# Sixteen full expert tiles of the first three batches run beside the last batch's chain

## The diff under test

- The experts are sorted by the number of rows that the first three batches give them, and expert weights go to slots 0 to 7 in this order; loads take the expert's number from a register. Sixteen full tiles of these rows get a first table, worked out on VectorE beside the last batch's sixth and seventh pair of heads; the rest of the rows, those of the last batch among them, gets a second table.
- The steps of the last batch (output projection, statistics, gate, routing, scatter) stand between the steps of tiles 0 to 12, and the splitting of slots 1 to 7 in tiles 0 to 13, two of the four pieces of a slot in each.
- The output tensor itself is the accumulator. The bias of the attention's output is added by a product on TensorE, where GpSimd added it to the residual.
- The two halves of a tile's second product go to one stretch of PSUM in three products of 256 columns (two of 512 and 256 before), the first buffer for the turned rows and that for the hidden parts are single.

```diff
-SPARE = TILES - 2 * TT
+EARLY = 16
+LATER = TILES - EARLY
...
+def slots_for(t):
+
+    return next((s for s in range(1, E) if t < -(-17 * s // 8)), E) if t < EARLY else E
...
+    def load(self, eng, slot, expert, i):
...
+            src = self.fc1[bass.ds(expert * D + i * P, P), :]
...
+    def add_rows(self, pool, t):
+        pool.wait_ge(self.y_done, t + 1)
+        pool.indirect_dma_start(self.T["acc"], bass.IndirectOffsetOnAxis(ap=self.x_token[:, t % X_RING], axis=0),
+                                self.y_out[:, t % Y_RING], None, compute_op=ALU.add).then_inc(self.row_added, 16)
...
+    def split(self, dve, t, half):
+        dve.wait_ge(self.gelu_done, 2 * t + half + 1)
+        if t >= 1:
+            dve.wait_ge(self.hid_used, 2 * (t - 1) + half + 1)
...
+    def y(self, dve, t):
+        e, dst = self.owner_of(dve, t), self.y_out[:, t % Y_RING]
+        if t == 0:
+            dve.wait_ge(self.b2_in, 16)
+        dve.wait_ge(self.hid_used, 2 * t + 2)
+        if t >= Y_RING:
+            dve.wait_ge(self.row_added, (t - Y_RING + 1) * 16)
+        dve.scalar_tensor_tensor(out=dst, in0=self.ps[:, self.Y_BANK + t % 2, 0:D], scalar=1 / F_SCALE,
+                                 in1=self.b2_all[:, bass.ds(e * D, D)], op0=ALU.mult, op1=ALU.add).then_inc(self.y_half_done, 1)
+        dve.wait_ge(self.y_half_done, t + 1)
+        dve.tensor_scalar(dst, dst, self.x_in[:, t % X_RING, bass.ds(e + MIX_AT, 1)], None, ALU.mult).then_inc(self.y_done, 1)
+
...
+    def fc1_ready(self, pe, t):
+        pe.wait_ge(self.x_lo_done, t + 1)
+        if t <= EARLY:
+            pe.wait_ge(self.W.lo_done, slots_for(t) * PIECES)
...
+    def fc2_part(self, pe, t, at, half, f):
+
+        c, w = slice(f * P, (f + 1) * P), self.W.w2[:, bass.ds(at + w2_at(0, half * 4 + f), 2 * D)]
+        out = self.ps[:, self.Y_BANK + t % 2, 0:D]
+        pe.matmul(out, self.hid_hi[:, half, c], w[:, 0:D], start=half == 0 and f == 0, stop=False, skip_group_check=True)
+        pe.matmul(out, self.hid_hi[:, half, c], w[:, D:2 * D], start=False, stop=False, skip_group_check=True)
+        return pe.matmul(out, self.hid_lo[:, half, c], w[:, 0:D], start=False, stop=half == 1 and f == 3, skip_group_check=True)
...
+    def half_tile(self, pe, t, half, at, at_next):
+
+        if at_next is not None and half == 0:
+            self.fc1_ready(pe, t + 1)
+        pe.wait_ge(self.hid_done, 2 * t + half + 1)
+        for f in range(4):
+            if at_next is not None:
+                h = self.fc1_part(pe, t + 1, at_next, half, f)
+            used = self.fc2_part(pe, t, at, half, f)
+        if at_next is not None:
+            h.then_inc(self.h_ready, 1)
+        used.then_inc(self.hid_used, 1)
...
+    SCATTER_AT = 9
+    GATE_TURN, LOGITS, GAP_EXP, RANKS, PLACE = (4, 5), 6, 7, 8, 9
+    STEP = {"logits": ((4, 3), (3, 6)), "top": ((5, 0), (4, 0)), "index": ((5, 1), (4, 1)), "gap": ((5, 3), (4, 2)),
+            "gap_exp": ((5, 5), (4, 5)), "chosen": ((5, 5), (4, 4)), "both": ((5, 6), (4, 5)), "share": ((6, 1), (4, 6)),
+            "mix": ((6, 3), (4, 7)), "rank": ((7, 4), (5, 4)), "rows": ((7, 6), (5, 5))}
...
+        sp.wait_ge(X.first_table, 4)
+        owners = [X.expert_of(sp, slot) for slot in range(E)]
+        for i in range(PIECES):
+            W.load(sp, 0, owners[0], i)
         sp.wait_ge(proj_ready, PAIRS * CHUNKS)
         for i in range(PIECES):
-            W.load(sp, 1, i)
+            W.load(sp, 1, owners[1], i)
+        sp.wait_ge(sorted_rows, LAST * 2 * NT * 16)
+        for t in range(X_RING):
+            X.load(sp, t)
+        sp.wait_ge(acc_set, LAST * 16)
+        X.load_bias(sp)
         for i in range(PIECES):
             sp.wait_ge(W.lo_done, i + 1)
-            W.load(sp, 4, i)
+            W.load(sp, 4, owners[4], i)
         sp.wait_ge(pv_done, UNITS_ALL)
-        for e in (2, 3):
+        for slot in (2, 3):
             for i in range(PIECES):
-                W.load(sp, e, i)
+                W.load(sp, slot, owners[slot], i)
+        for i in range(PIECES):
+            sp.wait_ge(W.lo_done, PIECES + i + 1)
+            W.load(sp, 5, owners[5], i)
         accumulator(LAST)
+        for t in range(X_RING, X_RING + 6):
+            X.load(sp, t)
+        for i in range(PIECES):
+            sp.wait_ge(W.lo_done, 4 * PIECES + i + 1)
+            W.load(sp, 6, owners[6], i)
+        for t in range(X_RING + 6, X_RING + 8):
+            X.load(sp, t)
+        for i in range(PIECES):
+            sp.wait_ge(W.lo_done, 5 * PIECES + i + 1)
+            W.load(sp, 7, owners[7], i)
+        for t in range(X_RING + 8, EARLY):
+            X.load(sp, t)
+        sp.wait_ge(X.later_table, 3)
+        sp.wait_ge(sorted_rows, B * 2 * NT * 16)
+        for t in range(EARLY, TILES):
+            X.load(sp, t)
+        sp.wait_ge(X.row_added, TILES * 16)
...
-        def residual(b):
-            pool.wait_ge(x_loaded, b * 16 + 16)
-            pool.wait_ge(bo_in, 16)
-            if b == 0:
-                pool.wait_ge(w_lo_done, 3)
-            pool.tensor_tensor(x1[:, b * NT:(b + 1) * NT, :], x_in,
-                               bo_all[:].unsqueeze(1).broadcast_to([P, NT, D]), ALU.add).then_inc(residual_done, 1)
...
+        pool.wait_ge(acc_cleared, 16)
+        pool.wait_ge(acc_set, LAST * 16)
+        for t in range(TILES):
+            if t == EARLY:
+                pool.wait_ge(acc_set, B * 16)
+            X.add_rows(pool, t)
+            if t == 1:
+                gate_root(LAST)
+            if SCATTER_AT <= t < SCATTER_AT + 4:
+                for c in range(2):
+                    scatter(LAST, t - SCATTER_AT, c)
+            if t + 1 < TILES:
+                pool.wait_ge(X.row_added, (t + 1) * 16)
...
+                    if u == UNITS_ALL - 2:
+                        act.activation(X.warm_gelu[:], X.warm_gelu[:], ACT.Gelu_apprx_tanh)
+                        X.x_hi(act, 0)
+                        X.x_hi(act, 1)
...
+        X.gelu(act, 0, 0)
         attn_hi(PAIRS - 1)
-        for i in range(PIECES):
-            W.hi(act, 1, i)
-        for k in range(KD):
-            gate_copy(LAST, k)
-        act.wait_ge(y_ready, out_no(LAST, OUT_TAIL, 1) + 1)
-        for i in range(PIECES):
-            W.hi(act, 2, i)
-        gap_of(LAST)
+        for t in range(TILES):
+            X.gelu(act, t, 1)
+            if t + 2 < TILES:
+                X.x_hi(act, t + 2)
+            if t < 2 * (E - 1):
+                slot, first = 1 + t // 2, t % 2 * 2
+                if slot == 2 and first == 0:
+                    act.wait_ge(y_ready, out_no(LAST, OUT_TAIL, 1) + 1)
+                if slot == E - 1 and first == 0:
+                    act.wait_ge(logits_ready, B)
+                W.hi(act, slot, first)
+                W.hi(act, slot, first + 1)
+            if t - 1 in GATE_TURN:
+                gate_copy(LAST, GATE_TURN.index(t - 1))
+            if t == GAP_EXP:
+                gap_of(LAST)
+            if t + 1 < TILES:
+                X.gelu(act, t + 1, 0)
...
+        def first_tiles(part):
...
+            if part == 5:
+                tile_table(0, EARLY, T["w_even"][:, 1])
...
+        def later_tiles():
+            dve.wait_ge(acc_set, B * 16)
...
+            tile_table(EARLY, LATER, free)
...
-                    if j == UNITS - 2:
+                    if j == UNITS - 2 and pair < PAIRS - 1:
...
+                    if u == UNITS_ALL - 2:
+                        dve.wait_ge(acc_set, LAST * 16)
+                        for t in range(NOW_RING):
+                            X.pick(dve, t)
+                        X.x_lo(dve, 0)
+                        X.x_lo(dve, 1)
+                        out_norm(pair)
...
+                        if b == LAST and m == 6:
+                            first_tiles(i)
...
+        X.split(dve, 0, 0)
+        for t in range(TILES):
+            if t > 0:
+                X.y(dve, t - 1)
+            X.split(dve, t, 1)
+            if t == 0:
+                attn_lo(PAIRS - 1)
+            if t + 3 < TILES:
+                if t + 3 == EARLY:
+                    dve.wait_ge(X.later_table, 3)
+                X.pick(dve, t + 3)
+            if t + 2 < TILES:
+                X.x_lo(dve, t + 2)
+            if t < 2 * (E - 1):
+                for i in range(t % 2 * 2, t % 2 * 2 + 2):
+                    W.lo(dve, 1 + t // 2, i)
+            if t in (1, 2):
+                output(LAST, OUT_TAIL, t - 1)
+            if t == 2:
+                for n in range(NT):
+                    gate_stat(LAST, n)
+                gate_moment(LAST)
+            if t == 4:
+                for n in range(NT):
+                    gate_norm(LAST, n)
+            if t == 5:
+                for n in range(NT):
+                    twice_norm(LAST, n)
+            if t == LOGITS + 1:
+                gate_logits(LAST)
+                route_top(LAST)
+                route_index(LAST)
+                route_gap(LAST)
+            if t == GAP_EXP + 1:
+                route_chosen(LAST)
```

(168 more changed lines are left out.)

510 lines of the change are left out of this document (203 added, 307 removed).

## The computation

```python
def xattn(latents, context, ...):                 # 16 heads of 64
    lat, ctx = layernorm(latents), layernorm(context)
    q, (k, v) = lat @ Wq, split(ctx @ Wkv)
    attn = softmax(clip(q @ k.T * 64 ** -0.5, -11, 11))
    return merge_heads(attn @ v) @ Wo + bo

def ffn(x, ...):                                  # 8 experts, two of them for each row
    top_vals, top_idx = top_k(x @ Wg, 2)
    comb = (one_hot(top_idx) * softmax(top_vals)) * alpha
    return sum(comb[:, e] * (gelu(layernorm_e(x) @ fc1_w[e] + fc1_b[e]) @ fc2_w[e] + fc2_b[e]) for e in range(8))

# x: (4, 512, 256), ctx: (4, 1024, 256), fc1_w: (8, 256, 1024), fc2_w: (8, 1024, 256)
x = x + xattn(layernorm(x), ctx, ...)
return x + ffn(layernorm(x), ...)
```

## The kernel as it stood

| | before |
|---|---|
| median of three runs | 1047.66 us |
| the profiled execution, its span | 1046.1 us, 1044.1 us |
| busy: TensorE, VectorE, ScalarE, GpSimd | 89%, 87%, 77%, 17% |
| TensorE busy, 700 to 740 us, granted clock | 34.23 us, 1.00 |
| TensorE busy, 740 to 760 us, granted clock | 5.19 us, 0.50 |
| TensorE busy, 780 to 790 us, granted clock | 0.00 us, 0.50 |
| TensorE busy, 840 to 870 us, granted clock | 29.86 us, 1.00 |
| VectorE busy, 740 to 760 and 780 to 790 us | 10.42 us, 9.64 us |

### Profiler output for the unedited kernel

The page is one execution under the profiler, slowest core; times in us unless marked ns, Lnnn a source line. Parts: engine busy times, 40 slices in busy tenths (PEclk is TensorE's granted clock), DMA queues, the critical chain, the costliest instruction groups (busy, mean ns, idle before and its releaser), DMA issues.

```text
span 1044.1 us, 32599 instructions
## 1 busy us (share of the span) xinstructions
PE 925.1 (89%) x13102; PEld 655.7 (63%) x13102; DVE 903.2 (87%) x1620; ACT 804.3 (77%) x1276; POOL 174.2 (17%) x167
## 2 busy tenths in 40 slices
PE   3888999999899999989999999999426999999993
PEld 2456567676567766656776666666324777777772
DVE  6999999899999999999999999999776966666662
ACT  5688888988888897888989889888446866666661
POOL 3220000012200006120000420000341223223231
PEclk9999999999999999999999999999657999999997
DMA  7610000270000045000005500003665422323223
GB/s 269 160 35 2 2 3 2 74 193 22 3 2 2 2 134 138 22 2 2 2 2 159 134 22 2 2 2 103 212 223 163 85 46 48 49 48 47 46 38 101
DMA packets 52416, 67.99 MB, mean 65 GB/s; under 512 B 3424, under 2 KB 48240, under 8 KB 52112
## 3 DMA queue, kind: packets, MB, share of 16 engines
q1 hardware_dynamic: 44608, 56.12, 18.6%
q0 software_dynamic: 7232, 9.60, 5.8%
q10 hardware_dynamic: 432, 0.19, 0.1%
HBM read 35.90 MB, written 32.10 MB: 65 GB/s over the span
## 4 chain that ended last, share of the span: by engine, by line
DVE 46%; PE 36%; ACT 8%; issue 5%; POOL 2%; DMA 2%; SPq 0%; ACTq 0%; DVEq 0%; POOLq 0%
DVE space L634 18%; DVE space L629 9%; DVE w L569 7%; PE ps L1373 6%; PE ps L960 4%; ACT space L480 4%; PE ps L1364 4%; PE ps L1366 3%; PE ps L1365 3%; PE ps L1375 3%; PE ps L918 3%; PE ps L1018 2%; POOL rows_by_expert L409 2%; DVE space L642 2%; PE ps L924 2%
## 5 line engine op out<-in xcount | busy, mean ns | idle before, releaser
L480 ACT ACTIVATE space<-space 128x1024 f16<-128x1024 f32 x256 | 267.7, 1055 | 74.8 <-DVE space L629 74.1
L634 DVE SCALAR_TENSOR_TENSOR space<-space 128x1024 f16<-128x1024 f16 x256 | 313.4, 1226 | 12.7 <-ACT space L480 11.9
L473 ACT ACTIVATE space<-ps 128x1024 f32<-128x1024 f32 x256 | 247.3, 1022 | 14.9 <-PE ps L960 14.7
L977 PE MATMUL ps<-w,space 128*128 128x65 f16 x2048 | 201.1, 195 | 8.6 <-DVE space L634 8.4
L979 PE MATMUL ps<-w,space 128*128 128x64 f16 x2048 | 201.1, 193 | 0.0
L981 PE MATMUL ps<-spare,space 128*128 128x65 f16 x2048 | 200.7, 194 | 0.0
L977 PEld LDWEIGHTS ps<-w,space 128*128 128x128 f16 x2048 | 187.4, 98 | 16.0 <-DVE space L634 10.7
L979 PEld LDWEIGHTS ps<-w,space 128*128 128x128 f16 x2048 | 186.9, 99 | 4.4
L960 PE MATMUL ps<-w 64*128 64x512 f16 x1536 | 188.5, 378 | 0.5 <-ACT space L473 0.5
L981 PEld LDWEIGHTS ps<-spare,space 128*128 128x128 f16 x2048 | 187.0, 97 | 0.0
L629 DVE TENSOR_SCALAR space<-space 128x1024 f32<-128x1024 f32 x256 | 169.8, 701 | 4.3 <-ACT space L473 3.6
(11 more groups left out here) (175 smaller groups left out, 1470.0 us busy)
## 6 DMA issues: line engine op xcount, KB each, us to landing
rows_by_expert<-blank SPq DMA_DIRECT2D x32, 530.0 KB, 12.5
w_even<-in_L_ffn_fc_w SPq DMA_DIRECT2D x12, 512.0 KB, 4.5
w_odd<-in_L_ffn_fc_w SPq DMA_DIRECT2D x12, 512.0 KB, 5.5
xf<-rows_by_expert SPq DMA_DIRECT2D x39, 132.5 KB, 2.1
w_even<-in_ctx SPq DMA_DIRECT2D x4, 1024.0 KB, 7.3
space<-in_L_ffn_fc_w SPq DMA_DIRECT2D x8, 512.0 KB, 10.5
w_even<-in_x SPq DMA_DIRECT2D x4, 512.0 KB, 5.6
space<-in_L_xattn_Wkv SPq DMA_DIRECT2D x2, 1024.0 KB, 15.1
```

The source lines that it names most:

```text
L473: act.activation(expo[:, u % E_RING], ps[:, bank:bank + 2, :].rearrange("p a b -> p (a b)"), ACT.Exp, scale=DH ** -0.5, bias=math.log(LO_S ...
L480: act.activation(p_hi[:, u % P_RING], expo[:, u % E_RING], ACT.Copy, scale=1 / LO_SCALE).then_inc(hi_done, 1)
L634: dve.scalar_tensor_tensor(out=p_lo[:, u % P_RING], in0=p_hi[:, u % P_RING], scalar=-LO_SCALE, in1=expo[:, u % E_RING], op0=ALU.mult, op1= ...
L977: pe.matmul(o_ps(h, n, OW), p_hi[:, slot, w], vals[:, parity, st, h, 0:OW], start=st == 0 and n == 0, stop=False, skip_group_check=True)
```

## Forecast, written ahead of the run

VectorE and TensorE bound attention, then the last batch's chain, then TensorE. Tiles filling the 52 us gap end TensorE near 1011 instead of 1025 us; dropping the copy saves 7 us: span about 1023, run 1024 us, between 1009 and 1038.

## On the chip

Change in run time: +0.78%.

The kernel after the change takes 1055.04 us (1054.06 to 1057.98, five runs) where the kernel before took 1047.26 us beside it: 1.0078 times as long, 95% interval 1.0055 to 1.01. It is slower by 7.8 us, 31 us over the forecast of 1024 us. The profiled execution has a span of 1052.4 us against 1044.1 us.

What follows compares the result with a forecast made beforehand.

Steps and rivals of the forecast that it cites:

- 24 tiles at 5.95 us are 143 us: Tiles after the first 14, paced by TensorE: each keeps the old kernel's 5.95 us, 143 us in all.
- 3 us for the last tile: End of TensorE's work: the last tile takes 3 us after the 24 tiles at 5.95 us.
- The gap: Last batch's chain running almost alone, 741.13 to 793.42 us: tiles fill these 52 us, about half given back to VectorE.
- the first product at 750 us: Start of the tiles: first expert product near 750 us, after some 5 us extra VectorE work and 4 us turning rows.
- 105 us for the first 14 tiles: Overlapped stage: VectorE's 6.0 us a tile gives 84 us, chain and second table some 18 us, with waits 105 us.
- 4 us for the wait for the scatter: At tile 16, which waits for the last batch's scatter: some 4 us lost.
- The copy at the end: End of the kernel: the accumulator's copy to the output falls away, saving 7 us.
- The 3 us from span to run: Close of the sum: the run is some 3 us longer than its span of about 1023 us.
- The way to the other side: First 14 tiles: in-order queues lock chain and tiles together, 9.5 us each instead of 7.5, 1052 us; slower: chance 0.05.
- The output step of two operations: Output step of the tiles: being shorter, it takes a little off the span; no size given.

## Looking back

### Why the prediction was wrong

**The main cause.** The kernel became slower because the second product of a tile was cut from two products into three, and the third one reads the low weights at an address of its own, which TensorE's instruction stream must add up in a register first. That is six address additions instead of five in each of a tile's eight steps, and in the traces two additions never start less than 0.112 us apart. With six a step takes 0.77 us on the mean, with five 0.67 us; a tile goes from 5.88 to 6.83 us. With this one addition taken out, and nine products and nine weight loads left in the step, the kernel took 1035.12 us instead of 1055.04 us. With two products, but the second at an address of its own, the loss came back: 1059.31 us, against 1037.99 us for two products without that address.

**"24 tiles at 5.95 us are 143 us": this step failed.** They took 6.83 us each. The pace was carried over from the trace of before, although the change rebuilds the inner step. The columns are the same in sum, 768 in the second product, and by columns nothing changes; I did not count the instructions between the products. From the turning of the rows of tile 16, the first that waits for the last batch's scatter, to TensorE's end it took 167.5 us (874.90 to 1042.39) where I had 146 us, with 3 us for the last tile. That is 21 of the 31 us of the miss, and it alone turned the sign. Of the rest of TensorE's 31.4 us, the first tile came 1.4 us late and the stage of 14 tiles took 8.5 us more. A busy share did not warn of it either: TensorE was 98% busy in the slow steps.

**The gap is filled, but most of it is given back: right, sized too small.** I had the first product at 750 us and it came at 752.05 us. I had 105 us for the first 14 tiles and 4 us for the wait for the scatter, 109 us in all; it took 117.5 us (757.40 to 874.90). The work on VectorE was the reason that I named, and in this kernel TensorE did wait for VectorE's split seven times, 12.2 us in all. The wait for the scatter was 4.9 us, near the 4 us of the sum. It is not a fixed cost: with the second product in two parts again it was 7.3 us, and with the last batch's eight scatters then issued together it was gone, and the kernel took 1031.74 us instead of 1037.99 us. The additional address did not lengthen this stage: without it, with nine products and all work on VectorE as it was, tile 15's rows were added at 893.31 us and not earlier than the 890.22 us of the kernel after. One term was missed. The exponential of the last batch's gate stands between Gelus on ScalarE, and each change of function loads a table, as ScalarE's timeline of after shows (start us, us):

```profile
816.56 1.28 ACT L735 ACT_TABLE_LOAD   x1
819.41 0.20 ACT L735 ACTIVATE gap_exp<-gap 128x4 f32<-128x4 f32 x1 [1.57 <-DVE gap L970]
819.63 1.28 ACT L215 ACT_TABLE_LOAD   x1
820.93 2.18 ACT L215 ACTIVATE spare<-ps,now 128x128 f32<-128x128 f32 x8
```

The Gelus that TensorE needs start 4.4 us after the first of these lines: two loads of 1.28 us, and 1.57 us of waiting for VectorE between them. The longest of the seven waits, 4.8 us, ends at 823.55 us behind these Gelus, and the granted clock is 0.83 from 820 to 830 us. What this costs in the end was not tried.

**The copy at the end: right, smaller than forecast.** I had 7 us. The last tile's rows are added 13.1 us later than before (1044.54 against 1031.41 us), the spans differ by 8.3 us, so 4.8 us are saved. From TensorE's end to the end of the span it is 10.0 us where the sum had 12 us, as the last addition also follows TensorE's end sooner (2.2 us, before 6.4 us). The 3 us from span to run that the sum closes with were 1.7 us (1054.1 against 1052.4), before 2.0 us.

**The way to the other side that I named did not happen.** I had put slower at 9.5 us instead of 7.5 us for each of the first 14 tiles, by queues that lock each other. They took 8.4 us each with all waits (117.5 / 14), and at tile 15 the kernel was still 7.6 us ahead of before. The slower side came from the tiles behind, in a stage that I took as unchanged.

**The output step of two operations: no gain shown, at a large cost.** With nine products, no additional address and the shorter output step the kernel took 1035.12 us, with two products and three operations 1037.99 us, and the ranges of the two overlap. The additional address, which came with the shorter step, took 19.9 us (1055.04 against 1035.12 us).

### What to carry to other kernels

Where a loop's addresses come from registers, count the address additions in one step as well as the columns: a product at another offset of the same tile is another addition. If the step already runs at the pace of its columns, one more can make it bound by its instructions; keep operands that are read one after the other behind one address. When a change rebuilds an inner step, its pace must be worked out anew even if the sum of columns is the same, and checked by counting products for each microsecond and not by the busy share.

### What the runs showed of the hardware

An address addition in TensorE's stream is not hidden without limit. Steps with six of them took 6.83 us (nine products) and 6.81 us (eight products) a tile, steps with five took 5.87 us (nine) and 5.89 us (eight). So the count of products and weight loads made no difference here and that of additions made 0.94 us a tile, 0.12 us for each. The traces of these kernels show where it comes from: an addition never started less than 0.112 us after the one before it, with a median of 0.124 us behind the four for the first matrix and 0.113 us behind those for the second. An estimate from these distances: six additions need 4 * 0.124 + 2 * 0.113 = 0.72 us, which is what the shortest steps with six took, and five need 0.61 us, just under the 0.66 us that the step takes by its products. What within the engine sets these distances stays open.

Nine weight loads of 128 columns in a step of 0.66 us are hidden, with products of 128 columns 0.05 to 0.06 us apart in the kernel with nine products and five additions. The Trainium skill, page "TensorE: Matmul & The Clock Gate", section "Wait — 56ns, not 53.3ns?", gives 55.6 ns from start to start for products of 128 columns at the upper clock. The trace agrees: in that kernel the six products of a step start from 930.46 to 930.74 us, 0.056 us apart.
